# A graph layer in another order: the second softmax between the first rows, and the rows stage begun within the graph stage

**Profile.** The page is one execution under the profiler, slowest core; times in us unless marked ns, Lnnn a source line. Parts: engine busy times, 40 slices in busy tenths (PEclk is TensorE's granted clock), DMA queues, the critical chain, the costliest instruction groups (busy, mean ns, idle before and its releaser), DMA issues. The chain is left out here.

```text
span 500.8 us, 7465 instructions
## 1 busy us (share of the span) xinstructions
PE 457.8 (91%) x2418; PEld 387.5 (77%) x2418; DVE 375.7 (75%) x767; ACT 311.3 (62%) x446; POOL 99.5 (20%) x105
## 2 busy tenths in 40 slices
PE   5999997889969999999999999997489999988992
PEld 5898986767857787878899878875268898977991
DVE  2777777389684679778576867646799999678886
ACT  4676665578643675564656455544778876724897
POOL 3445457000000000000001033101133223124320
PEclk9999999999988999999999999999589999989997
DMA  5621220000000000000000000000222110000223
GB/s 192 209 64 49 56 59 5 1 0 0 1 0 0 1 1 1 0 2 0 0 1 1 1 1 1 0 1 1 63 63 64 50 56 0 2 2 0 105 97 134
DMA packets 8522, 16.09 MB, mean 32 GB/s; under 512 B 1456, under 2 KB 1840, under 8 KB 8240
## 3 DMA queue, kind: packets, MB, share of 16 engines
q1 hardware_dynamic: 8496, 15.75, 9.7%
HBM read 11.56 MB, written 4.19 MB: 31 GB/s over the span
## 5 line engine op out<-in xcount | busy, mean ns | idle before, releaser
L565 ACT ACTIVATE gate<-ps,bias_gate 128x1024 f32<-128x1024 f32 (+1 forms) x115 | 119.3, 1087 | 61.9 <-PE ps L1005 60.5
L1005 PE MATMUL ps<-hT_hi,wl_hi 128*128 128x512 f32 (+1 forms) x230 | 73.7, 403 | 6.8 <-DVE adj_edge L740 4.2
L1005 PE MATMUL ps<-hT_hi,wl_lo 128*128 128x512 f32 (+1 forms) x230 | 73.0, 400 | 0.0
L1005 PE MATMUL ps<-hT_lo,wl_hi 128*128 128x512 f32 (+1 forms) x230 | 69.3, 401 | 0.1
L810 DVE TENSOR_TENSOR gate<-gate,tanh_c 128x1024 f32<-128x1024 f32 (+1 forms) x31 | 36.9, 1190 | 38.7 <-ACT tanh_c L542 38.6
L452 POOL TENSOR_TENSOR h_whole<-hT_hi,hT_lo 128x1024 f32<-128x1024 f32 x6 | 16.0, 2658 | 245.9 <-PE ps L1005 245.9
L1005 PEld LDWEIGHTS ps<-hT_hi,wl_hi 128*128 128x128 f32 x230 | 43.1, 191 | 18.2 <-issue 6.1
L1005 PEld LDWEIGHTS ps<-hT_lo,wl_hi 128*128 128x128 f32 x230 | 43.4, 191 | 11.5 <-DVE hT_lo L828 0.6
L1005 PEld LDWEIGHTS ps<-hT_hi,wl_lo 128*128 128x128 f32 x230 | 43.7, 192 | 10.8
L542 ACT ACTIVATE tanh_c<-cell 128x1024 f32<-128x1024 f32 (+1 forms) x24 | 24.5, 1022 | 35.9 <-DVE cell L775 19.3
L777 DVE TENSOR_TENSOR gate<-gate 128x1024 f32<-128x1024 f32 (+1 forms) x16 | 19.3, 1208 | 28.5 <-ACT gate L565 28.5
(11 more groups left out here) (161 smaller groups left out, 971.3 us busy)
## 6 DMA issues: line engine op xcount, KB each, us to landing
xs<-in_x SPq DMA_DIRECT2D x32, 256.0 KB, 2.6
out<-res SPq DMA_DIRECT2D x14, 256.0 KB, 2.0
wl_raw<-in_WihT SPq DMA_DIRECT2D x1, 1024.0 KB, 5.0
wl_raw<-in_WhhT SPq DMA_DIRECT2D x1, 1024.0 KB, 5.5
out<-res_last SPq DMA_DIRECT2D x2, 256.0 KB, 2.0
adjT_raw<-in_adjT SPq DMA_DIRECT2D x1, 256.0 KB, 2.6
adj_raw<-in_adj SPq DMA_DIRECT2D x1, 256.0 KB, 2.9
layers_raw<-in_layers SPq DMA_DIRECT2D x1, 192.5 KB, 4.0
```

The costliest lines, as they stand in the source:

```text
L565: nc.scalar.activation(flat(gate[g][par], nw), ps[:, 2 * g:2 * g + 2, 0:nw * HB], GATE_FUNC[g], bias=bias_gate[:, p - 1, r:r + 1]).then_in ...
L1005: return nc.tensor.matmul(out_, lhsT, rhs, start=start, stop=stop, skip_group_check=True)
```

**Old kernel.**

| what | before |
|---|---|
| median of 3 runs | 502.3 us |
| the profiled execution, its own time | 502.62 us |
| its span | 500.8 us |
| TensorE matmul busy (x2418) | 457.8 us, 91% |
| TensorE weight load busy (x2418) | 387.5 us, 77% |
| VectorE busy (x767) | 375.7 us, 75% |
| ScalarE busy (x446) | 311.3 us, 62% |
| GpSimd busy (x105) | 99.5 us, 20% |
| graph stage begins | 351.4 us from the span's start |
| first product of the rows stage | 445.3 us from the span's start |

**Task.**

```python
h = relu(einsum('ts,bsh->bth', adj, x @ Wg0 + bg0))
h = relu(einsum('ts,bsh->bth', adj, h @ Wg1 + bg1))
for p in range(1, 5):                      # windows of p nodes
    last = lstm_last(Wih[p-1], Whh[p-1], bih[p-1], bhh[p-1], windows(h, p))
    h = h.at[:, arange(256 // p) * p + p - 1, :].set(last)
x = layernorm(x + h)
# second layer, H = x
Xq, Xv = H @ W_lin.T, H @ W_val.T          # 4 heads of 32
e = einsum('behd,hd->beh', leaky_relu(Xq[:, src] + Xq[:, dst], 0.2), a)
e = e + log(adj[src, dst] + 1e-8)
attn = softmax of e over the edges of one src
Y = segment_sum(attn * Xv[:, dst], src)
x = layernorm(x + Y @ W_out.T)
```

**Patch.**

- The graph stage of ScalarE, VectorE and TensorE is no longer run to its end first: from slot 20 (`ROWS_AT`) on, each slot also does slot 0, 1 or 2 of the rows stage. The two stages' buffers no longer share memory.
- The second half's softmax stands in the rows stage's slots 3 to 7. The first half's ends one slot earlier.
- The copy into `h_pair` is gone: the transposes read `h_whole`, where neighbouring nodes of one graph lie 32 elements apart.
- Of the four groups of the layer norm in the graph stage, two are done by ScalarE (scale and shift; GpSimd makes the shift), two by VectorE as before, and ahead of the statistics of the next step. VectorE's `both_lo` comes before the aggregation.
- GpSimd's `x1_lo` waits for VectorE's normalisation of the next step.

```diff
--- before.py
+++ after.py
@@ -188,7 +188,6 @@
-    h_pair = [sb("graph", f"h_pair{i}", [P, 2, T]) for i in range(2)]
...
-    stacks["graph"].close()
...
     stacks["rows"].close()
+    stacks["graph"].close()
...
@@ -273,9 +273,9 @@
 
         return 16 * (j // 2 + 1) if isinstance(j, int) else j * 8 + (16 - 8 * par)
 
-    def stages(eng, n, last, head, body, ahead=0):
-
-        for i in range(head):
+    def stages(eng, n, last, head, body, ahead=0, done=0):
+
+        for i in range(done, head):
             body(i, i % 2)
         stop = n - ahead - (n - ahead - head) % 2
         with eng.Fori(head, stop - 1, 2) as i:
@@ -284,6 +284,22 @@
         for i in range(stop, n + last):
             body(i, i % 2)
 
+    def straight(n, last, body):
+
+        for i in range(n + last):
+            body(i, i % 2)
+
+    def joined(eng, n, graph_last, rows_last, head, graph, rows):
+
+        for i in range(n + graph_last):
+            graph(i, i % 2)
+            if i >= ROWS_AT:
+                rows(i - ROWS_AT, (i - ROWS_AT) % 2)
+        first = n + graph_last - ROWS_AT
+        for r in range(first, head):
+            rows(r, r % 2)
+        stages(eng, n, rows_last, head, rows, done=head)
+
     def valid(j, n=NK):
         return not isinstance(j, int) or 0 <= j < n
 
@@ -307,6 +323,8 @@
         return gate[GATE_G][par] if st["p"] == 1 else cell[st["slot"]]
 
 
+    ACT_GROUPS = 2
+    ROWS_AT = NK + 4
     SCORES_AT = NK
     SHIFT_AT = NK + 1
 
@@ -452,13 +470,24 @@
                 nc.gpsimd.tensor_tensor(whole, hi.bitcast(F32), lo.bitcast(F32), ALU.add).then_inc(sum_ready, 1)
 
         def graph(i, par):
+            if valid(i - 1):
+
+                pool.wait_ge(rstd_ready, i)
+                ge(pool, x1_scalar, i - 2)
+                for g in range(ACT_GROUPS):
+                    last = nc.gpsimd.tensor_scalar(shift[1 - par][:, g:g + 1], mv[1 - par][:, g, 0:1], rstd[1 - par][:, g:g + 1], -1.0,
+                                                   ALU.mult, ALU.mult)
+                last.then_inc(g_shift, 1)
             if valid(i - 2):
 
                 pool.wait_ge(x1_high, i - 1)
+                if valid(i - 1):
+
+                    pool.wait_ge(x1_ready, i)
                 nc.gpsimd.tensor_tensor(x1_lo[par][:, :, :], x1[:, bass.ds(i - 2, 1)].rearrange("p k g d -> p (k g) d"),
                                         x1_hi[par][:, :, :].bitcast(F32), ALU.subtract).then_inc(x1_split, 1)
 
-        stages(pool, NK, 2, 4, graph)
+        straight(NK, 2, graph)
 
         attn_k = attn[:, :, :, :].rearrange("p (k b) j h -> p k (b j h)", b=2)
 
@@ -570,18 +599,6 @@
             if not starts_at(n + 1):
                 tanh_cell(n)
 
-        def pair_of(j, par):
-
-            ge(act, t_ps, j - 1)
-            nc.scalar.copy(h_pair[par][:, :, :], h_whole[:, :, bass.ds(j * 2, 2)].rearrange("f t b -> f b t")
-                           ).then_inc(hp_ready, 1)
-
-
-        act.wait_ge(sum_ready, SUMS)
-        act.wait_ge(last_h, len(JW[SK]))
-        pair_of(0, 0)
-        pair_of(1, 1)
-
         act.wait_ge(last_h, len(JW[SK]) + 1)
 
 
@@ -605,25 +622,29 @@
             if valid(i - 2):
 
                 act.wait_ge(x1_ready, i - 1)
+                act.wait_ge(x1_scalar, i - 1)
                 ge(act, gv_ps, i - 3)
                 nc.scalar.copy(x1_hi[par][:, :, :], x1[:, bass.ds(i - 2, 1)].rearrange("p k g d -> p (k g) d")).then_inc(x1_high, 1)
-            if valid(i + 2):
-                pair_of(i + 2, par)
             if valid(i - 4):
 
                 act.wait_ge(gv_ps, i - 3)
                 ge(act, v_ps, i - 5)
                 nc.scalar.copy(dst_x[par][:, :, :], ps_gv[par][:, :, E:2 * E]).then_inc(dst_ready, 1)
                 nc.scalar.copy(both_hi[par][:, :, :], ps_gv[par][:, :, 0:E]).then_inc(both_high, 1)
+            if valid(i - 1):
+
+                act.wait_ge(g_shift, i)
+                for g in range(ACT_GROUPS):
+                    last = nc.scalar.activation(x1[:, i - 1, g, :], y[1 - par][:, g, :], ACT.Identity,
+                                                bias=shift[1 - par][:, g:g + 1], scale=rstd[1 - par][:, g:g + 1])
+                last.then_inc(x1_scalar, 1)
             if valid(i):
                 act.wait_ge(mv_ready, i + 1)
                 nc.scalar.activation(std[par][:, :], mv[par][:, :, 1], ACT.Sqrt, bias=eps_ln[:, :]).then_inc(std_ready, 1)
 
-        stages(act, NK, 6, 8, graph, ahead=2)
-
-        exponentials(1)
-
         def rows(i, par):
+            if isinstance(i, int) and i == 4:
+                exponentials(1)
             if valid(i - 2):
 
                 act.wait_ge(yt_ps, i - 1)
@@ -647,7 +668,7 @@
                 act.wait_ge(zmv_ready, i - 3)
                 nc.scalar.activation(std[par][:, :], mv[par][:, :, 1], ACT.Sqrt, bias=eps_ln[:, :]).then_inc(zstd_ready, 1)
 
-        stages(act, NK, 6, 8, rows)
+        joined(act, NK, 6, 6, 8, graph, rows)
 
 
     @block.vector
@@ -903,10 +924,12 @@
                 dve.wait_ge(x_in[par], every_other(i, par) + 16 * NK // 2)
 
                 ge(dve, x1_ready, i - 1)
+                ge(dve, x1_scalar, i - 1)
                 nc.vector.tensor_tensor(y[par][:, :, :].rearrange("p g d -> p (g d)"), ps_t,
                                         xs[par][:, :, :, :].rearrange("p b j d -> p (b j d)"), ALU.add).then_inc(y_ready, 1)
             if valid(i - 1):
                 dve.wait_ge(std_ready, i)
+                ge(dve, x1_scalar, i - 2)
                 nc.vector.reciprocal(rstd[1 - par][:, :], std[1 - par][:, :]).then_inc(rstd_ready, 1)
             if valid(i - 6):
 
@@ -914,44 +937,36 @@
                 ge(dve, s_ps, i - 7)
                 nc.vector.scalar_tensor_tensor(out=lr[par][:, :, :], in0=qs[par][:, :, :], scalar=SLOPE,
                                                in1=qs[par][:, :, :], op0=ALU.mult, op1=ALU.max).then_inc(lr_ready, 1)
+            if valid(i - 1):
+                dve.wait_ge(rstd_ready, i)
+                dst_rows = x1[:, bass.ds(i - 1, 1)].rearrange("p k g d -> p (k g) d")
+                for g in range(ACT_GROUPS, 2 * JT):
+                    last = nc.vector.tensor_scalar(dst_rows[:, g, :], y[1 - par][:, g, :], mv[1 - par][:, g, 0:1],
+                                                   rstd[1 - par][:, g:g + 1], ALU.subtract, ALU.mult)
+                last.then_inc(x1_ready, 1)
             if valid(i):
                 dve.wait_ge(y_ready, i + 1)
                 for g in range(2 * JT):
                     last = nc.vector.bn_stats(stat[par][:, g, :], y[par][:, g, :])
                 last.then_inc(stats_ready, 1)
-            if valid(i - 1):
-                dve.wait_ge(rstd_ready, i)
-                dst_rows = x1[:, bass.ds(i - 1, 1)].rearrange("p k g d -> p (k g) d")
-                for g in range(2 * JT):
-                    if g == 2 * JT - 1 and valid(i):
-
-                        dve.wait_ge(stats_ready, i + 1)
-                    last = nc.vector.tensor_scalar(dst_rows[:, g, :], y[1 - par][:, g, :], mv[1 - par][:, g, 0:1],
-                                                   rstd[1 - par][:, g:g + 1], ALU.subtract, ALU.mult)
-                last.then_inc(x1_ready, 1)
+            if valid(i - 4):
+
+                dve.wait_ge(both_high, i - 3)
+                nc.vector.tensor_tensor(both_lo[par][:, :, :], ps_gv[par][:, :, 0:E], both_hi[par][:, :, :].bitcast(F32),
+                                        ALU.subtract).then_inc(both_split, 1)
+
             if valid(i):
 
-                if isinstance(i, int) and i == 0:
-                    dve.wait_ge(stats_ready, 1)
+                dve.wait_ge(stats_ready, i + 1)
+                ge(dve, g_shift, i - 1)
                 for g in range(2 * JT):
                     last = nc.vector.bn_aggr(mv[par][:, g, :], stat[par][:, g, :])
                 last.then_inc(mv_ready, 1)
-            if valid(i - 4):
-
-                dve.wait_ge(both_high, i - 3)
-                nc.vector.tensor_tensor(both_lo[par][:, :, :], ps_gv[par][:, :, 0:E], both_hi[par][:, :, :].bitcast(F32),
-                                        ALU.subtract).then_inc(both_split, 1)
-
             for at, part in ((SCORES_AT, row_scores), (SHIFT_AT, maxima), (SHIFT_AT + 1, exp_sums),
-                             (SHIFT_AT + 2, reciprocals), (SHIFT_AT + 3, weights)):
+                             (SHIFT_AT + 2, reciprocals), (SHIFT_AT + 2, weights), (SHIFT_AT + 3, attn_of)):
                 if isinstance(i, int) and i == at:
                     part(0)
 
-        stages(dve, NK, 6, 8, graph)
-
-        attn_of(0)
-        for part in (row_scores, maxima, exp_sums, reciprocals, weights, attn_of):
-            part(1)
 
 
 
@@ -989,8 +1004,11 @@
                 for g in range(2 * JT):
                     last = nc.vector.bn_aggr(mv[par][:, g, :], stat[par][:, g, :])
                 last.then_inc(zmv_ready, 1)
-
-        stages(dve, NK, 5, 8, rows)
```

(53 more changed lines are left out.)

**After the run.** The kernel needs nearly the same time, 0.34% more.

With the change the kernel takes 504.2 us (median of 12 runs, 503.89 to 507.15) against 502.41 us before in the same session; the ratio is 1.0034, 95% interval 1.0019 to 1.0049. It became slower by about 1.7 us. A ratio sets the fast executions of one session against each other, so it need not be the quotient of the two medians, and one execution of the fourth experiment, of 903.55 us, is left out of it. The profiled execution took 504.48 us, its span is 502.7 us.

The account below looks back on a forecast made before the run. TensorE was taken to bound the middle of the graph stage, with gains only where it waits: 502.3 - 3 (start) - 3 (passage), and about 1 us paid for strided transposes, gives 497.5 us; 491 to 505 us in 8 of 10 cases.

Parts of the forecast that it names:

- The start of the graph stage wins about 3 us: Graph stage's start, TensorE waiting at half clock: dropping the copy and halving VectorE's normalisation wins about 3 us.
- The middle slots can't become shorter, since TensorE binds them: Middle of the graph stage: TensorE, without idle time, sets 4.81 us a slot; relieving VectorE takes none of its work away.
- The strided transposes cost about 1 us in all: Graph stage's transposes reading h_whole 32 elements apart: TensorE likelier pays little, about 1 us; packed input took 0.43 us.
- The feared 6.9 us: Counter-case for the graph stage: strided transposes double like ScalarE's copy, 16 x 0.43 = 6.9 us on TensorE.
- Scatters that begin three slots earlier, and a softmax laid between rows, win back about 3 of TensorE's 4 idle us in the passage: Passage from graph to rows stage: both together win about 3 us, possible TensorE waits for VectorE's sums already counted in.
- The earlier start of the rows stage itself is a gain: Passage to the rows stage: scatters beginning three slots earlier help win about 3 us together with the softmax; no separate size.
- The counter-case of 506 us: Strongest other way: strided transposes double, second softmax wins nothing between rows, only the start's 3 us are gained; no own chance.
- The chance of 0.22: Whole kernel: chance given to a time within 0.5%; faster by over 0.5% had 0.58, slower 0.20.

Follow-up runs that it names:

- the fourth experiment: Changed kernel, but the rows stage begins only behind the graph stage; second softmax still spread over slots 3 to 7: 503.44 us, ratio 1.0003 to the kernel before.

**Why the prediction was wrong.**

497.5 us was predicted (the terms add up to 497.3), with 491 to 505 us as the range; 504.2 us was measured. That lies within the range, but a gain of about 5 us was forecast and the kernel became 0.34% slower, so the direction was wrong.

**The main cause of the slower time is the second softmax between the rows.** With the graph stage's part of the change alone the kernel took 499.96 us, 0.81% less than before (ratio 0.9919). With that part and the softmax spread over the rows stage's slots 3 to 7, but the stages not joined, it took 503.44 us, no different from before (ratio 1.0003): spreading costs 0.84%, 4.2 us, all that the graph stage wins. With the stages joined it costs 0.62%, as the ratio is 0.9972 with the softmax whole and 1.0034 with it spread. In the traces TensorE takes 13.10 us from the second to the seventh product with W_out before the change, 13.09 us with the graph stage's part alone, 19.86 us with the softmax spread and the stages not joined, and 19.87 us with the whole change. Adding 3.4 us of VectorE work among those slots made the changed kernel 3.5 us slower still (ratio to before 1.0104 in place of 1.0034), and the same work ahead of the first sum of rows left it as it was (1.0027). So VectorE sets the time between the rows, and had its room just ahead of them.

A sum agrees with it. A step of the rows stage takes VectorE 0.69 + 0.18 + 0.84 + 0.17 + 0.37 = 2.25 us (sum, reciprocal, statistics, shift, aggregation) and TensorE 2.62 us: 0.37 us to spare. The pieces of the softmax in the four slots 4 to 7 (maxima, sums, reciprocal and weights, copy of the weights) take 2.27 + 2.95 + 2.17 + 0.45 = 7.84 us from their first start to their last end. Four slots thus need 4 x 2.25 + 7.84 = 16.8 us of VectorE against 4 x 2.62 = 10.5 us of TensorE, an excess of 6.3 us, as an estimate from these rows; from the second to the seventh product with W_out TensorE lost 6.77 us. That the two come so close is partly luck. Between the first maxima (451.55 us) and the last copy (467.81 us) VectorE was busy with these pieces and three steps for 13.54 of 16.26 us; 1.83 us of the rest it waited for ScalarE's root, and no run took this wait away by itself. And 1.75 us of TensorE's loss are the half clock behind a wait. Before, the whole softmax ran from 444.35 to 455.39 us, while the first product with W_out began at 451.88 us: VectorE would have had nothing else to do for most of it.

Point by point:

- *The start of the graph stage wins about 3 us.* Right in size, and a little small: slot 17 is reached 3.81 us earlier, and the part alone gains 4.1 us by its ratio, 3.5 us by its median. But only 1.78 us of the 3.81 are there at the first gather, where the forecast put them; the rest is won behind it, where a wait of 2.04 us for VectorE's `both_lo` is gone, which the forecast did not name.
- *The middle slots can't become shorter, since TensorE binds them.* Right: 4.81 us before, 4.79 us after, though VectorE's work there fell.
- *The strided transposes cost about 1 us in all.* They cost nothing: 0.44 us a slot in place of 0.43. The feared 6.9 us did not come.
- *Scatters that begin three slots earlier, and a softmax laid between rows, win back about 3 of TensorE's 4 idle us in the passage.* This is the step that failed. The whole change is 1.15% (5.8 us) slower than its graph part alone, by their ratios to the kernel before, where 3 us less were forecast. TensorE came to the second product with W_out 5.26 us earlier than before, and to the seventh 1.51 us later. The forecast did see that the softmax might make TensorE wait, with VectorE busy 7.49 and 8.74 of 10 us there, but it counted this in the 3 us and did not add up what VectorE has to do in each slot. The idle parts of such windows can only be used by work that is ready there: the sums are not ready before TensorE's first products with W_out, and the softmax was what filled the time until then. After, VectorE was busy 0.85 of the 10 us from 440 on, and 9.17 of the 10 us from 458 on.
- *The earlier start of the rows stage itself is a gain.* No run shows a gain: with the softmax kept whole, joining the stages took the kernel from 0.9919 (0.9890 to 0.9948) to 0.9972 (0.9948 to 0.9997) of the time before, and with the softmax spread from 1.0003 to 1.0034, where the intervals overlap. How much it loses stays open: with the softmax whole it is 2.7 us by the ratios, 1.1 us by the medians and 1.7 us in the two traces. On TensorE the first scatters now stand ahead of the last scores, wait 0.97 us for GpSimd's values, and take 3.66 us at the half clock; the scores, with which the softmax begins, come 7.24 us behind the transposes of the first half's weights in place of 2.94 us in the kernel that keeps the softmax whole and does not join. That this delay is the reason is read from the two traces and was not tried by itself.
- *The counter-case of 506 us,* strided transposes that double and a softmax that wins nothing between the rows: the first did not come, and the second was too mild, since the softmax loses there, and that alone gave back the gain. The chance of 0.22 for a time within 0.5% covered what was measured.

ScalarE's exponential, which stood ahead of the copy into `yt` that TensorE waited 2.52 us for, looks like the culprit in the list of waits; moved behind that copy, it left the time where it was (505.53 us, ratio 1.0039), since the waits moved on to the softmax's weights (2.46 us in place of 0.54) and to a later copy (1.51 us).

**What to carry to other kernels.**

A busy share says how much idle time an engine has, not what could run in it: before work is spread out, ask what the engine could do in the place that the work leaves, and add up its load slot by slot against the engine that binds. A long serial chain like a softmax belongs where its engine waits for another stage to fill, and a wait in the list is only the cause if the time moves when it is taken away. Where a stage is begun earlier, look at what its first instructions stand ahead of in each engine's order.

**What the runs showed of the hardware.**

- TensorE's transposes took no longer from an input whose elements lie 32 elements (128 bytes) apart: 0.44 us for four, against 0.43 us from a packed one; their weight loads read 0.64 us against 0.59. ScalarE's copy from the same layout took 1.16 us, its packed cast of `x`, of as many elements and from SBUF too, 0.62 us (at 399.32 us, before the change). The Trainium skill, "SBUF — State Buffer", section "Door 1: The DMA port swizzle", says that each access which crosses to a new 16-byte line of SBUF pays a penalty. ScalarE's rows agree; TensorE's weight loads do not show it beyond 0.05 us.
- A wait of TensorE can cost more than its length: in the changed kernel the scatters behind the idle 2.52 us ran at the half clock (0.50 granted from 455 to 458 us), 3.64 us for what takes 1.89 us, 1.75 us more. It did not always: with 3.4 us of VectorE work added in slot 6, the scatters behind an equal wait of 2.52 us took 1.97 us, at a granted clock of 1.00.
- Four normalisations of 128x128 on VectorE took 1.99 us while GpSimd's `x_lo` ran (before, at 395.50 us), and 1.10 us where it did not (at 358.60 us). After, with `x_lo` held back until they are done, two take 0.60 us.
